# Products of zeros added to the score loops of two attentions in a four-layer transformer kernel

## The diff under test

In the second attention's score loop, one product of zeros is issued ahead of every fourth score from the ninth on (30 in all), into the bank that this score then overwrites. In the first attention, two products of zeros are issued at each of the waves 1 and 2 (4 in all), into the bank of the value products, which the first value product overwrites; ahead of them TensorE now waits at wave 1 for the values of both batches, a wait that stood at wave 3 before.

```diff
@@ -530,6 +530,8 @@
                                 pe.wait_ge(s[f"stage{i % RING}"], staged(i))
                         if e >= ring:
                             pe.wait_ge(s["b_exp"], e - ring + 1)
+                        if e % 4 == 0 and e >= 8:
+                            keep_warm(1, score_bank(v, e))
                         rows = slice(SP * j, SP * (j + 1))
                         mm(ps[:, score_bank(v, e), :], kg[i % RING][rows, kt * P:(kt + 1) * P], qg[i % RING][rows, :],
                            start=True, stop=True).then_inc(s["b_raw"], 1)
@@ -610,6 +612,10 @@
                                 turn_max(i + 1)
                             if h % 16 == 6 and 2 <= i < NG:
                                 spread_sums(i // 2 - 1)
+                            if v == 0 and h == 1:
+                                pe.wait_ge(s["v_ready"], B * TT)
+                            if v == 0 and h in (1, 2):
+                                keep_warm(2, out_bank(v, 0))
                             if v == 0 and h == NE // 2 - LAG // 2:
                                 pe.wait_ge(s["a_max"], NE // 2 - 1)
                             if v == 0 and NE // 2 - LAG // 2 <= h < NE // 2:
```

## The computation

```python
q = q * cos + rotate_half(q) * sin
k = k * cos + rotate_half(k) * sin
attn = jnp.einsum('bhnd,bhmd->bhnm', q, k) * scale
attn = jax.nn.softmax(attn, axis=-1)
out = jnp.einsum('bhnm,bhmd->bhnd', attn, v)
out = out.transpose(0, 2, 1, 3).reshape(B, N, C) @ Wo
```

```python
attn = jnp.einsum('bhqd,bhkd->bhqk', q, k) + attn_bias
attn = jax.nn.softmax(attn, axis=-1)
out = jnp.einsum('bhqk,bhkd->bhqd', attn, v)
out = out.transpose(0, 2, 1, 3).reshape(b, l, c)
return out @ proj_w.T + proj_b
```

## Baseline

| | before |
|---|---|
| median of 3 runs | 353.73 us (348.9 to 356.04) |
| profiled execution, its own time | 351.06 us |
| its span in the trace | 349.3 us |
| TensorE busy (matmuls) | 296.5 us, 85% |
| TensorE weight loads | 112.3 us, 32% |
| VectorE busy | 221.7 us, 63% |
| ScalarE busy | 230.0 us, 66% |
| GpSimd busy | 44.9 us, 13% |
| mean granted TensorE clock | 0.932 |

### Profiler output for the unedited kernel

One profiled execution on the slowest core, in us unless ns is written; L12 is line 12 of the kernel. 1 busy time (PEld: TensorE's weight loads), 2 busy tenths in 40 slices (PEclk: granted clock), 3 DMA queues, 4 the chain that ended last, 5 costly groups with the idle time before them and its releaser, 6 DMA issues.

```text
span 349.3 us, 4032 instructions
## 1 busy us (share of the span) xinstructions
PE 296.5 (85%) x1445; PEld 112.3 (32%) x1445; DVE 221.7 (63%) x249; ACT 230.0 (66%) x357; POOL 44.9 (13%) x38
## 2 busy tenths in 40 slices
PE   8789999899787777777889889996689898897886
PEld 2546533333222222222223233431122332324232
DVE  1873486778958979879200301469999999973201
ACT  5558676525558887888775393679787979662280
POOL 7000330139000000000000001128200000000300
PEclk9998999989959999999999999996898989678999
DMA  7931800250410110110000000045411110000001
GB/s 237 423 145 43 318 1 0 62 187 8 182 37 27 62 64 9 55 63 2 4 1 2 0 0 0 0 137 210 150 63 61 60 62 0 2 0 0 0 1 66
DMA packets 9799, 23.96 MB, mean 69 GB/s; under 512 B 1008, under 2 KB 1136, under 8 KB 9264
## 3 DMA queue, kind: packets, MB, share of 16 engines
q1 hardware_dynamic: 9776, 23.66, 19.2%
HBM read 17.50 MB, written 8.13 MB: 73 GB/s over the span
## 4 chain that ended last, share of the span: by engine, by line
PE 58%; DVE 24%; ACT 13%; issue 4%; ACTq 0%; DVEq 0%
DVE prob L969 16%; PE ps L553 11%; PE ps L507 9%; ACT prob L1293 6%; PE ps L420 6%; PE ps L412 4%; PE ps L391 4%; PE ps L381 4%; PE ps L396 4%; DVE mx L901 2%; PE ps L534 2%; PE ps L643 2%; ACT lnv L1158 1%; ACT rstd L1160 1%; PE ps L580 1%
## 5 line engine op out<-in xcount | busy, mean ns | idle before, releaser
L901 DVE TENSOR_REDUCE mx<-ps 128x2 f32<-128x1024 f32 x64 | 76.9, 1221 | 15.4 <-PE ps L492 15.4
L553 PE MATMUL ps<-prob,vx 128*32 128x512 f32 x512 | 78.0, 685 | 9.8 <-DVE prob L969 9.7
L1293 ACT ACTIVATE prob<-ps 128x512 f32<-128x512 f32 x128 | 70.0, 595 | 24.7 <-PE ps L507 22.4
L969 DVE TENSOR_TENSOR prob<-prob,bias_k_exp 128x2048 f32<-128x2048 f32 x32 | 73.5, 2354 | 2.5 <-ACT prob L1276 2.4
L1276 ACT ACTIVATE prob<-ps 128x1024 f32<-128x1024 f32 x64 | 61.4, 1031 | 14.8 <-PE ps L534 8.8
L507 PE MATMUL ps<-qg,kg 32*128 32x512 f32 x128 | 33.4, 510 | 21.7 <-ACT prob L1293 20.7
L1382 POOL TENSOR_SCALAR state_b<-state,gate_b 128x512 f32<-128x512 f32 x10 | 15.6, 1566 | 242.6 <-DVE state L819 242.0
L492 PE MATMUL ps<-kg,qg 32*128 32x512 f32 x128 | 33.3, 528 | 0.4
L507 PEld LDWEIGHTS ps<-qg,kg 32*128 32x128 f32 x128 | 13.3, 189 | 57.3 <-ACT prob L1293 42.4
L534 PE MATMUL ps<-qg,kg 32*128 32x512 f32 x128 | 24.1, 567 | 4.0 <-ACT prob L1276 3.2
L412 PE MATMUL ps<-xm,weights 128*128 128x512 f32 x44 | 20.7, 605 | 4.6 <-DVE xm L807 2.7
(11 more groups left out here) (187 smaller groups left out, 342.7 us busy)
## 6 DMA issues: line engine op xcount, KB each, us to landing
qg<-split_q SPq DMA_DIRECT2D x14, 256.0 KB, 2.7
kg<-split_k SPq DMA_DIRECT2D x14, 256.0 KB, 3.0
weights<-weights_in SPq DMA_DIRECT2D x1, 2116.0 KB, 14.2
weights<-weights_in SPq DMA_DIRECT2D x1, 1536.0 KB, 9.6
bias_k<-bias_by_key SPq DMA_DIRECT2D x1, 1024.0 KB, 17.8
weights<-bias_by_query SPq DMA_DIRECT2D x1, 1024.0 KB, 4.8
split_q<-rows_q SPq DMA_DIRECT2D x2, 512.0 KB, 7.4
split_k<-rows_k SPq DMA_DIRECT2D x2, 512.0 KB, 8.1
```

The source lines that it names most:

```text
L553: last = mm(ps[SP * j:SP * (j + 1), out_bank(v, i // 2), :], vx[:, i, kt, j, :], prob_of(4 * n + j), start=(i % 2 == 0 and kt == 0), stop= ...
L901: V.tensor_reduce(dst, ps[:, max_bank(p):max_bank(p) + 2, :], AX.X, ALU.max).then_inc(s["a_max"], 1)
L969: V.tensor_tensor(four, four, bk_exp[:, kt, :].unsqueeze(1).to_broadcast([P, HG, T]), ALU.mult).then_inc(s["dv_biased"], 1)
L1293: A(prob_of(e), ps[:, score_bank(v, e), :], ACT.Exp).then_inc(s["b_exp"], 1)
```

## Expected

The prediction took TensorE's rate to be on the path in the first attention and VectorE to set the second's end. From 353.7 us, minus 2.3, minus 2, about 0.5 back, it gave 349.5 us, range 344.5 to 354.

## Timing with the edit

Change in run time: +4.7%.

The changed kernel takes 368.79 us (median of 4; 366.46 to 397.16) against 352.68 us of the kernel before on the same chip: a ratio of 1.047, 95% interval 1.034 to 1.061. It is slower, and the forecast was a little faster. Ratios compare the fast executions of both kernels alone, so the execution of 397.16 us (mean granted clock 0.822) isn't in this one.

The account below looks back on a forecast made before the run.

Parts of the forecast that it names:

- VectorE sets the end of the second attention; only its 2.5 us of waiting can be won: Second attention: 32 multiplications by the biases at 2.354 us set the end, with only 2.5 us idle before them.
- the forecast gain of 2 us from these products: Second attention: the 30 products win idle time from the half clock at 304 to 308 us, about 2 us.
- The added products are nearly free, since TensorE is idle for a third of each 2.35 us: Second attention: 30 more products, some 8 us of TensorE at full clock, mostly fit into its idle time.
- An added product costs 0.43 us at half clock: Second attention's start: an added product takes some 0.43 us in front of a score the exponential waits for.
- The products keep the clock up, so the falls go away: Both attentions: added products fill TensorE's gaps and hold the granted clock; three chances in four for the first attention.
- The first attention wins 3 us with four products: First attention, 96 to 100 us at clock 0.50: 1.31 us lost a round, about 3 us to win.
- The sum: From the median of 353.7 us: minus 2.3, minus 2, about 0.5 back for added products, near 349.5 us.
- The way to slower that the prediction named: Second attention: the clock falls all the same and all 30 products push VectorE back, about 361 us; slower 0.05.

## Review

### Why the prediction was wrong

The main cause of the slowdown is the place of the 30 products in the second attention. A product on all 128 rows stood between the second and the third of four score products that each use 32 rows and had run side by side. At half clock a round of four scores and their value products then takes 3.85 us in place of 2.59 us, TensorE becomes slower than VectorE (2.36 us a round), and the clock, which falls at the start of this loop, stays at half from about 233 to 291 us. VectorE waited 20.9 us where it had waited 2.5. A round here is the work on four scores, with VectorE's one multiplication by the biases. With the same 30 products put two scores later, so that the fours stay whole, the kernel took 344.1 us against 347.5 us of the kernel before (ratio 0.991, 0.986 to 0.997); with products of 8 columns in place of 512 at the place of the change it lost as much as the change did (364.3 us, ratio 1.047).

Point by point:

- *VectorE sets the end of the second attention; only its 2.5 us of waiting can be won.* Right for the kernel before. With the products two scores later the wait fell to 0.1 us, but it was 0.1 us as well in the traced execution that had only the first attention's part. So the forecast gain of 2 us from these products isn't shown.
- *The added products are nearly free, since TensorE is idle for a third of each 2.35 us.* This is the step that failed. It holds at full clock alone: there the changed kernel's rounds take 2.18 us with the cut and the product, and from 296 to 328 us VectorE waits only 2.2 us. At half clock TensorE had no idle time to give: 2.59 us a round was already over 2.36 us. The trace of before showed this in the very stretch that was cited for the possible gain, 304 to 308 us, TensorE busy 4.00 of 4 us.
- *An added product costs 0.43 us at half clock* (in the sentence on how the change could be slower). It cost 1.26 us: 0.53 us of its own and 0.73 us for the second pair of scores, which no longer ran with the first. I had counted TensorE's products by number and length and hadn't looked at which of them ran together: the timeline had the scores as x4 in 0.80 us.
- *The products keep the clock up, so the falls go away.* Half right, and the wrong half counts. Behind 291 us the clock of the changed kernel stays at 1.00 to the loop's end. But the loop begins with a fall that the products don't prevent, and under cut rounds the clock didn't return for some 58 us, although TensorE was busy for 9.5 us or more of every 10 from 242 us on. 13 rounds from 238.57 to 291.81 us took 53.2 us, and VectorE's work for them is 13 x 2.36 = 30.7 us; of the 22.5 us between them, 18.4 us show as added waiting, as VectorE was still busy without a break until about 248.5 us. The Trainium skill's page "TensorE: Matmul & The Clock Gate", section "What's actually happening", says that the throttle is set by how busy TensorE has been and that activity releases it. By that alone a TensorE busy for 10.00 of 10 us would have had its clock back; the rows show busy 10.00 of 10 from 252 to 262 us at 0.50. Here the page's rule and the rows differ, and the rows decide: with three full-width products in each gap the clock was back in about 10 us, and with whole fours in about 4 to 10 us.
- *The first attention wins 3 us with four products.* Right in the traces: its stage went from 142.2 to 139.3 us with the clock at 1.00 in place of 0.50 between 96 and 104 us, and the earlier wait cost nothing that shows. All seven traces with these four products have the clock at 1.00 there; the kernel before was traced once. With this part alone the medians were 347.4 and 347.5 us (ratio 0.996, 0.988 to 1.004), so over many executions a gain isn't shown. The kernel before varies by itself, 343.5 to 360.0 us over thirteen executions of one comparison, and only some may have this fall.

The sum had a slip as well: 353.7 minus 2.3 minus 2 plus 0.5 is 349.9 us, not 349.5. It doesn't matter beside 16 us.

The way to slower that the prediction named (about 361 us, the clock falls all the same and the products push VectorE back) came true in its direction, at a chance of 0.05. Its mechanism was right in part: half clock and VectorE pushed back, but by the parted scores more than by the product's own time, and over some 13 rounds, not all 30. Its loss of some 7 us was too low against the 16 us between the medians, and its chance was too low too, as its condition, half clock at the start of the loop, was to be read in the trace before (0.50 from 240 to 244 us) and not a risk.

What stays open: why cut rounds go without the full clock. With three products between the pairs it came back, but that doesn't tell rows in use from anything else in which these rounds differ. What ended the half clock at 291 us in the changed kernel isn't settled either: eight 128-column products, the first of them at 289.03 us, stand just ahead of it. The same stretch, at 286.08 us, stands just ahead of the return at about 288 us where the products began only with score 32. But with the 8-column products three such stretches (283.88, 314.89 and 345.90 us) passed at half clock.

### What to carry to other kernels

Before you put a filler product into a loop, look in the timeline for products that run side by side (one row, x4, about as long as one of them), and put the filler at a border where another kind of product follows anyway. Price it at the clock that the stretch has, not at full clock: where the round at half clock is already longer than the round of the engine that sets the end, all that is added is paid in full, and the half clock can stay for tens of us, as here. Two scores further on, the same 30 products turned a loss of 4.7% into a time 0.9% below the kernel before, the first attention's part included.

### What the runs showed of the hardware that I had not expected

- Four products on 32 rows each take 0.80 us at half clock, and two take 0.79 us: the second pair is free when nothing stands between, and a full-width product of only 8 columns (0.19 us) is enough to part them.
- TensorE busy for 9.5 us or more of every 10 kept a granted clock of 0.50 for over 50 us in the changed kernel, and, busy for 10.00 of every 10 us, to the end of the loop, over 100 us, in one execution with the short products. One kernel could go either way: with the products only from score 32 on, four executions took from 346.25 to 376.04 us.
